# Edges sorted by source in two segments, and the second aggregation moved into the block that scatters them

## The diff under test

The columns are cut into segments of 504 and 280 columns. Each is sorted by source for itself, so counts, starts, item tables and ranks are made for each. A segment of 126 runs has 126 + 48 = 174 items, one of 70 runs 70 + 48 = 118: 292 in all, where there were 196 + 48 = 244. The third block is gone: its work stands at the end of each engine's program in the scatter's block, behind the loop over the dense groups. ScalarE issues the loads of sorted rows (SyncE did), those of the first segment as soon as the first 504 columns have been scattered, the others when all have. The sums and the buffers of the aggregation lie in `acc` and in `h1`, which the dense work has left by then.

```diff
-ITS4 = (RUNS + NT - 1) // STEP4
+SEGMENTS = ((0, 9 * 56), (9 * 56, NC))
+ITEMS4 = tuple((c1 - c0) // RUN + NT - 1 for c0, c1 in SEGMENTS)
+NL = sum(ITEMS4)
+ITS4 = NL // STEP4
+ITS4_FIRST = ITEMS4[0] // STEP4
...
# first block, ScalarE
-                        nc.scalar.activation(junk2[:, :], src_f[:, :], ACT.Sign, scale=-1.0, bias=thr_h[:, ds(b, 1)],
-                                             accum_out=cum[:, 1, ds(b + 1, 1)]).then_inc(s_cnt2, 1)
+                        for n, (c0, c1) in enumerate(SEGMENTS):
+                            last = nc.scalar.activation(junk2[:, c0:c1], src_f[:, c0:c1], ACT.Sign, scale=-1.0, bias=thr_h[:, ds(b, 1)],
+                                                        accum_out=cum[:, 1 + n, ds(b + 1, 1)])
+                        last.then_inc(s_cnt2, 1)
...
# first block, VectorE, after 96 items
+                    for n, (c0, c1) in enumerate(SEGMENTS):
+                        own.add(nc.vector.tensor_copy(starts[:, :], psum[:, 0, n * P:n * P + NB + 1]))
...
+                        item_tables(P * RUN, c0 // RUN, c1 // RUN)
+                        dve.sem_inc(s_tab, 1)
+                        dve.wait_ge(s_tabT, 2 + n)
+                        i0, i1 = sum(ITEMS4[:n]), sum(ITEMS4[:n + 1])
+                        own.add(nc.vector.tensor_copy(row4_i[:, :, i0:i1], psum[0:1, 2 + n, :].rearrange("p (k i) -> p k i", k=2)[:, :, 0:i1 - i0]))
+                        own.sync()
...
-                            nc.vector.tensor_tensor_scan(rank[:, :], mask, kb[:, :], base[:, ds(n, 1)],
-                                                         ALU.add, ALU.bypass).then_inc(s_rank, 1)
+                            for m, (c0, c1) in enumerate(SEGMENTS):
+                                last = nc.vector.tensor_tensor_scan(rank[:, c0:c1], mask[:, c0:c1], kb[:, c0:c1], base[:, m, ds(n, 1)],
+                                                                    ALU.add, ALU.bypass)
+                            last.then_inc(s_rank, 1)
...
# second block, ScalarE, after its loop over the groups
                     act.wait_ge(s_hx, NG * 16 + 1)
+                    act.wait_ge(s_a, NG * len(PAIRS))
+                    act.dma_start(tile_bi[:, :], item_d[0:1, :].partition_broadcast(P).squeeze(1)).then_inc(s_rst, 16)
+                    act.dma_start(items4[:, :], item_d).then_inc(s_rst, 16)
+                    act.wait_ge(s_rst, 48)
+                    for turn in range(TURNS):
+                        act.wait_ge(s_sca[turn], LANDED[0][turn])
...
+                    with act.Fori(0, ITS4_FIRST) as it:
+                        loads(it)
+                    for turn in range(TURNS):
+                        act.wait_ge(s_sca[turn], LANDED[1][turn])
+                    with act.Fori(ITS4_FIRST, ITS4) as it:
+                        loads(it)
...
# second block, TensorE, after its loop over the groups
+                    pe.wait_ge(s_hc5, NG * 4 + 1)
+                    pe.sem_inc(s_prd, STEP4)
+                    def products(it, u):
...
+                    with pe.Fori(0, ITS4) as it:
+                        for u in range(STEP4):
+                            products(it, u)
...
# second block, VectorE, after its loop over the groups
+                    dve.sem_inc(s_add, RING)
+                    own = Chain(dve, s_own4)
+                    dve.wait_ge(s_a, NG * len(PAIRS))
+                    dve.wait_ge(s_hx, NG * 16 + 1)
+                    own.add(nc.vector.memset(aggT[:, :, :], 0.0))
```

More of the change, by code:

```diff
@@ L459, in _, with item_tables @@
                     columns(2, w_c)
-                    def item_tables(runs_per_item):
+                    def item_tables(runs_per_item, first, end):
                         shift = runs_per_item.bit_length() - 1
@@ L490, in item_tables @@
                         own.sync()
-                        own.add(nc.vector.tensor_scalar(tab[:, 1, :], tab[:, 1, :], float(RUNS - 1), None, ALU.min))
+                        own.add(nc.vector.tensor_scalar(tab[:, 1, :], tab[:, 1, :], float(first), float(end - 1), ALU.add, ALU.min))
                         own.sync()
@@ L556, in _ @@
                     dve.wait_ge(s_cnt2, NB + 1)
-                    own.add(nc.vector.tensor_scalar(cum[:, 1, 1:NB + 1], cum[:, 1, 1:NB + 1], float(NC), 0.5, ALU.add, ALU.mult))
+                    for n, (c0, c1) in enumerate(SEGMENTS):
+                        own.add(nc.vector.tensor_scalar(cum[:, 1 + n, 1:NB + 1], cum[:, 1 + n, 1:NB + 1], float(c1 - c0), 0.5, ALU.add, ALU.mult))
                     own.sync()
-                    own.add(nc.vector.tensor_tensor(cnt[:, :], cum[:, 1, 1:NB + 1], cum[:, 1, 0:NB], ALU.subtract))
+                    for n in range(len(SEGMENTS)):
+                        own.add(nc.vector.tensor_tensor(cnt[:, n, :], cum[:, 1 + n, 1:NB + 1], cum[:, 1 + n, 0:NB], ALU.subtract))
                     own.sync()
@@ L562, in _ @@
                     dve.wait_ge(s_off, 2)
[L563 to L572, removed]
+                    for n, (c0, c1) in enumerate(SEGMENTS):
+                        own.add(nc.vector.tensor_copy(starts[:, :], psum[:, 0, n * P:n * P + NB + 1]))
+                        own.sync()
+                        own.add(nc.vector.tensor_tensor(base[:, n, 0:NB], psum[:, 1, n * P:n * P + NB], starts[:, 0:NB], ALU.add))
+                        own.sync()
+                        own.add(nc.vector.tensor_scalar(base[:, n, 0:NB], base[:, n, 0:NB], float(c0 * P - 1), None, ALU.add))
+                        item_tables(P * RUN, c0 // RUN, c1 // RUN)
[3 more added lines that the diff above has]
+                        own.add(nc.vector.tensor_copy(row4_i[:, :, i0:i1], psum[0:1, 2 + n, :].rearrange("p (k i) -> p k i", k=2)[:, :, 0:i1 - i0]))
+                        own.sync()
                     dve.sem_inc(s_row, 1)
@@ L645, in _ @@
                     pe.wait_ge(s_cum, 2)
[L646 to L649, removed]
+                    for n in range(len(SEGMENTS)):
+                        nc.tensor.matmul(psum[:, 0, n * P:n * P + NB + 1], ones[:, :], cum[:, 1 + n, :], start=True, stop=True)
+                        last = nc.tensor.matmul(psum[:, 1, n * P:n * P + NB], upper[:, :], cnt[:, n, :], start=True, stop=True)
+                    last.then_inc(s_off, 1)
+                    for n in range(len(SEGMENTS)):
+                        pe.wait_ge(s_tab, 2 + n)
+                        in_rows(2 + n, (0, 1)).then_inc(s_tabT, 1)
                     pe.wait_ge(s_row, 2)
@@ L661, in build @@
         s_hx = sem("l1_part_moved")
+        flat = acc[:, :, :].rearrange("p b d -> p (b d)")
+        sums = flat[:, 0:NB * P].rearrange("p (b n) -> p b n", b=NB)
+        spare = flat[:, NB * P:NB * D]
         with ExitStack() as ph3:
@@ L693, in build @@
             gw1 = sb("gw1", [P, 2, 4, P], f32, ph3)
+            aggT = sums[0:EA + 1, :, :]
+            rows4 = spare[:, 0:STEP4 * RUN * ER].rearrange("p (u c f) -> p u c f", u=STEP4, c=RUN)
+            tables = spare[:, STEP4 * RUN * ER:STEP4 * RUN * ER + 3 * NL].rearrange("p (n i) -> p n i", n=3)
+            items4, tile_bi, tile_b = tables[0:2, 0, :].bitcast(i32), tables[:, 1, :].bitcast(i32), tables[:, 2, :]
+            degrees = spare[0:NB, STEP4 * RUN * ER + 3 * NL:STEP4 * RUN * ER + 3 * NL + P]
+            hot4 = h1[:, :, :].rearrange("p m n -> p (m n)")[:, 0:RING * RUN * P].rearrange("p (u c n) -> p u c n", u=RING, c=RUN)
+            LANDED = tuple(tuple(sum(16 * EACH for b in range(c1 // EACH) if b % TURNS == turn) for turn in range(TURNS)) for c0, c1 in SEGMENTS)
+            s_own4 = sem("later_vector_own")
+            s_one = sem("l1_onehot_ready")
+            s_prd = sem("l1_products")
+            s_add = sem("l1_added")
+            s_row4 = [sem(f"l1_rows_loaded{u}") for u in range(STEP4)]
+            s_deg = sem("l1_degrees_in_psum")
+            s_deg_in = sem("l1_degrees_moved")
             s_w3 = sem("weights")
@@ L881, in _, with runs_of, load, loads @@
                     act.wait_ge(s_hx, NG * 16 + 1)
+                    act.wait_ge(s_a, NG * len(PAIRS))
[4 more added lines that the diff above has]
+                        act.wait_ge(s_sca[turn], LANDED[0][turn])
+                    def runs_of(first, count):
+                        return nc.values_load_multi_w_load_instructions(
+                            items4[1:2, ds(first, count)], [mybir.EngineType.Activation], min_val=0, max_val=NC // RUN - 1,
+                            skip_runtime_bounds_check_because="a run's number is clamped to its segment's last")[1]
+                    def load(it, u, run):
+                        act.wait_ge(s_prd, it * STEP4 + u + 1)
+                        act.dma_start(rows4[:, u, :, :], edges_d[ds(run * (P * RUN), P * RUN), :].rearrange(
+                            "(p c) f -> p c f", c=RUN)).then_inc(s_row4[u], 16)
+                    def loads(it):
+                        for half in range(2):
```

(209 more changed lines are left out.)

1337 lines of the change are left out of this document (547 added, 790 removed).

## What the kernel has to compute

```python
x = x + _L0_gnn_ref(_layernorm(x), src, dst, edge_weight, ...)      # gather, weigh, sum by dst
x = x + _L0_ffn_ref(_layernorm(x), ...)                             # small mixture of experts
x = x + _L1_gnn_ref(_layernorm(x), edge_index, edge_attr_64, ...)   # sums by src, see below
x = x + _L1_ffn_ref(_layernorm(x), ...)                             # 8 experts, top 2

sums = segment_sum(edge_attr, src, num_segments=n)
counts = segment_sum(ones, src, num_segments=n)
edge_attr_agg = sums / maximum(counts, 1.0)[:, None]
combined = concatenate([x, edge_attr_agg, u_expanded], axis=1)
h = relu(combined @ W1 + b1)
return h @ W2 + b2
```

## Where the time went without the edit

| | before |
|---|---|
| median of 3 runs | 3868.61 us (3868.43 to 3883.4) |
| profiled execution, its own time | 3868.1 us |
| profiled execution, span of the trace | 3866.3 us |
| TensorE busy | 2609.5 us (67%) |
| VectorE busy | 1288.3 us (33%) |
| GpSimd busy | 1844.7 us (48%) |
| scatters (784), first and last start | 1266.7 to 2513.8 us |
| matmuls of the second aggregation, first and last start | 2536.9 to 2760.1 us |

### One profiled run, no edit

One profiled execution on the slowest core, in us unless ns is written; L12 is line 12 of the kernel. 1 busy time (PEld: TensorE's weight loads), 2 busy tenths in 40 slices (PEclk: granted clock), 3 DMA queues, 4 the chain that ended last, 5 costly groups with the idle time before them and its releaser, 6 DMA issues. The chain is left out here.

```text
span 3866.3 us, 45474 instructions
## 1 busy us (share of the span) xinstructions
PE 2609.5 (67%) x10777; PEld 1938.2 (50%) x10778; DVE 1288.3 (33%) x3021; ACT 924.9 (24%) x2074; POOL 1844.7 (48%) x1932
## 2 busy tenths in 40 slices
PE   0454455455566475656556465689898499999998
PEld 0333334344444333333333343379665488888866
DVE  6211124566753111111111111179655322222232
ACT  5444322222222121211111112100144111111122
POOL 4566666666665655656565666600214522222222
PEclk9766667677877676767777777799888699999999
DMA  6233322232322211111121111055643444444454
GB/s 197 79 89 91 90 87 87 86 88 87 91 85 77 86 53 46 61 40 60 39 71 40 60 41 60 31 153 147 181 125 126 135 113 110 105 114 113 111 165 137
DMA packets 199192, 363.20 MB, mean 94 GB/s; under 512 B 47365, under 2 KB 129774, under 8 KB 197231
## 3 DMA queue, kind: packets, MB, share of 16 engines
q0 software_dynamic: 83072, 157.64, 15.5%
q1 hardware_dynamic: 113632, 190.78, 15.3%
q10 hardware_dynamic: 2448, 14.33, 0.9%
HBM read 280.63 MB, written 81.98 MB: 94 GB/s over the span
## 5 line engine op out<-in xcount | busy, mean ns | idle before, releaser
L815 POOL DMA_INDIRECT sorted_edges<-stage,sidx x784 | 754.0, 962 | 489.0 <-issue 236.0
L640 PE MATMUL psum<-rows,shared 128*128 x1984 | 638.9, 480 | 499.4 <-issue 364.4
L330 POOL DMA_INDIRECT rows<-xn_rows,idx x784 | 749.3, 956 | 429.0 <-issue 239.6
L640 PEld LDWEIGHTS psum<-rows,shared 128*128 128x128 f32 x1984 | 453.1, 240 | 685.3 <-issue 617.0
L380 ACT ACTIVATE rows<-rows,w_c 128x256 f32<-128x256 f32 x784 | 336.4, 496 | 748.6 <-DMA rows<-xn_rows,idx 697.8
L1616 PE MATMUL psum<-xr 128*128 128x256 f32 x1344 | 299.7, 381 | 1.0 <-issue 1.0
L1627 PE MATMUL psum<-fw,xr 128*128 x1344 | 297.0, 379 | 0.0
L548 DVE TENSOR_TENSOR acc<-acc,psum 128x256 f32 x248 | 103.0, 415 | 564.2 <-remote 387.3
L1616 PEld LDWEIGHTS psum<-xr 128*128 128x128 f32 x1344 | 257.1, 191 | 36.8 <-issue 1.4
L1627 PEld LDWEIGHTS psum<-fw,xr 128*128 128x128 f32 x1344 | 252.1, 190 | 32.5
L1403 POOL DMA_INDIRECT out_y_dram<-xr,sums x84 | 130.7, 1556 | 237.4 <-ACT xr L1494 224.4
(11 more groups left out here) (311 smaller groups left out, 3215.2 us busy)
## 6 DMA issues: line engine op xcount, KB each, us to landing
xr<-in_f_W_dram SPq DMA_DIRECT2D x66, 1024.0 KB, 5.0
rows<-sorted_edges SPq DMA_DIRECT2D x244, 132.0 KB, 2.1
stage<-in_attr_dram SPq DMA_DIRECT2D x28, 924.0 KB, 4.1
rows<-xn_rows,idx POOLq DMA_INDIRECT x784
sorted_edges<-stage,sidx POOLq DMA_INDIRECT x784
hidden_parts<-h ACTq DMA_DIRECT2D x7, 1792.0 KB
hx<-hidden_parts SPq DMA_DIRECT2D x7, 1792.0 KB
h<-dispatched SPq DMA_DIRECT2D x42, 265.0 KB
```

The lines of the kernel that those rows point to most:

```text
L330: pool.indirect_dma_start(out=rows[:, c, :], out_offset=None, in_=xn_d, in_offset=bass.IndirectOffsetOnAxis(ap=idx[:, c:c + 1], axis=0)).t ...
L640: last = nc.tensor.matmul(psum[:, bank(u), 0:D], hot[:, u, c, :], rows[:, ds(slots[k] + c, 1), :].squeeze(1), start=c == 0, stop=c == RUN - 1)
L815: pool.indirect_dma_start(out=edges_d, out_offset=bass.IndirectOffsetOnAxis(ap=sidx[:, h, c:c + 1], axis=0), in_=stage[:, h, c, :], in_off ...
```

## Timing with the edit

The kernel now needs 1.3% more time.

The changed kernel took 3924.59 us (median of 9 runs, 3915.85 to 3935.3) where the kernel before took 3872.84 us (median of 10 runs): a ratio of 1.013 with a 95% interval of 1.0112 to 1.0147, so about 50 us slower. The two profiled executions lie further apart, 3866.3 and 3928.1 us of span, and stage by stage that difference of 61.8 us reads as follows.

What follows compares the result with a forecast made beforehand. Dense work, not the scatter, was taken to end the block, with the extra items on the path: 3868.6 + 44 (items) - 2 (block change) + 4 (second table) = about 3914 us, range 3898 to 3932.

Steps and rivals of the forecast that it cites:

- The segments bring no overlap: End of the scatter's block: dense work to about 2521.8 us outlasts the last scatter, started at 2513.8, so no overlap.
- 48 items at 0.915 us: Second aggregation: 48 extra items lie on the path at full price, adding 44 us with nothing to hide behind.
- One change of blocks less: Between dense work and second aggregation: clearing of the sums can begin once the last store lands, perhaps 2 us sooner.
- The second item table repeats some 15 us of VectorE: First block: a second table repeats some 15 us on VectorE; queued gathers cover most, 4 us allowed.
- The strongest way to a faster kernel: Dense loop runs ahead of scatter, hiding 70 of first segment's 159 us: 3844 us; faster by over 0.5% given 0.05.

## Looking back

### Why the prediction was right

The cause of the slowdown is that cutting the edges into two segments makes 292 items of 244, and the 48 extra ones lie on the path at their full price: the second aggregation took 268.8 us instead of 223.2. The second item table adds less, 6.5 us where it could be read on one chip. A kernel with one segment, but 48 items that add nothing, was 1.53% slower than the kernel before (1.25 to 1.81%), the changed kernel beside it 1.52%; one segment without such items was only 0.2% slower, and three segments, with 96 extra items, 3.0%.

- *The segments bring no overlap, since the dense work and not the scatter ends the block.* Right. The new work stands behind the dense loop in each engine's program, and writes its one-hots into a buffer that the dense work's last store still reads; the last scatter started at 2528.2 us, the last store of the dense work was issued at 2537.4, and the first load of sorted rows at 2547.4. With the first loads held until both segments were scattered, the kernel had the same ratio, 1.0135 as against 1.013.
- *48 items at 0.915 us are 44 us.* Right: 45.6 us between the two traces, and 43.8 us for the empty items.
- *One change of blocks less saves 2 us.* Mis-sized: from the last store to the first matmul it was 14.0 us before and 13.6 after, so 0.4 us. The kernel with one segment, which has only the move, was 0.07 to 0.32% slower than the kernel before, so on the whole the move saved nothing. Where its few microseconds went is not settled; in its one trace the 244 items took 225.8 us where they had taken 223.2.
- *The second item table repeats some 15 us of VectorE, and gathers already queued cover all but 4 us.* The mechanism was wrong in both halves, and the errors partly cancel, which is luck. The 16 us read from the trace of the kernel before held one wait of 9.0 us; a table takes 6.7 us. And the queue is used up by the first table: gathers run on only while there are free slots, and in this program slots come free only when TensorE takes up the items again, which waits for the tables. The halt of GpSimd's gathers at the tables, waiting for a free slot, was 2.9, 11.2 and 19.2 us with one, two and three tables in executions without a long wait on VectorE, about 8 us for each table, and the first block ended 6.5 us later with two tables than with one (1252.4 and 1245.9 us). Where VectorE was held for 16.4 us beside, with two tables, the halt was 20.4 us; that is the profiled execution of the changed kernel, whose first block ended 12.4 us later than that of the kernel before.
- *The strongest way to a faster kernel, the dense loop running ahead of the scatter.* It did not happen: from the first scatter to the last store it was 1256.2 us before and 1258.2 after, and the last scatter still started ahead of that store.

The sum came out about 10 us low, at 3914 where 3924.59 us was measured. Some 4 us of that is its starting point: it set out from 3868.6 us, and beside the changed kernel the kernel before took 3872.84 us. The forecast shift was 46 us, the measured one 51.8. Of the other 6 us the readings above give 2.5 to the item table and 1.6 to the change of blocks; the rest is within what executions differ by.

### What to carry to other kernels

Before work is cut so that its first part can start early, ask what the engines that would do it are busy with at that moment: behind a loop in the same program order, an early input is worth nothing. Price the cut by what it multiplies; here every cut adds one item for each of 48 tile borders, and an item costs the same whether it is full or empty. And where a queue of gathers is to hide a pause, compare the pause with the free slots: here each further table of 6.7 us lengthened the halt of the gathers by about 8 us. Before a stretch of an engine's time is taken as the price of repeating it, take out the waits in it.

### What the runs showed that was not expected

The dense work under the scatter, whose instructions are the same in all these kernels, took from 1223.1 to 1258.2 us from the first scatter to the last store, and on one chip 1223.9, 1240.9 and 1250.0 us in three profiled executions. That is larger than the second table's 6.5 us, and it is why times of a few runs cannot show that term and traces have to. Its cause is not known; the mean granted clock of TensorE in that stage was 0.71 to 0.73 of full speed in all eight traces, 0.72 in the shortest and in that of 1250.0 us, so the clock does not tell them apart.

VectorE's wait at the item tables also changes: the same copy, in the same program, began 16.4 us after the operation ahead of it in one execution and 2.1 us in another. The short wait ended beside running gathers; the long one ended 0.7 us after the last gather before the halt, and a cast of the kernel before, after 9.0 us, 0.1 us behind such a gather. That looks as if the gathers had held VectorE, but with the loads held back for both segments a cast waited 6.1 us and began while a gather ran. So the cause stays open.

And the kernel before took 3872.84 us when it was measured beside the changed kernel, and later 3824.45 and 3827.59 us on two chips, 1.2% less, so only times measured side by side can be compared.
